# Second tile's transposes right behind the shared network, first expert gating ahead of the additions, nine scatters for ten

## The diff under test

The second slot tile's transposes move from behind the first tile's second up product to right behind the shared network's last early down product, and use PSUM bank 3 in place of 5. The first two copies of the shared result (`yT`, first half) go from VectorE to ScalarE. VectorE makes the second tile's columns before the additions, and the first tile's gating after the second of five additions. The two 64-row scatters of the last token tile become one of 128 rows: ScalarE copies the 64 rows to the other half of the partitions, and VectorE copies their positions, before the positions are announced.

```diff
@@ -295,6 +295,7 @@
         owner_ready = sem("owner_ready")
         xs_zero = sem("xs_zero")
         scattered = sem("scattered")
+        last_pair = sem("last_pair")
         pe_x = sem("pe_x")
         x_hi = sem("x_hi")
         x_col = sem("x_col")
@@ -397,7 +398,7 @@
             def load_rows(j):
                 sp.dma_start(xrow[:, j % X_RING, :], xs_dram[P * j:P * j + P, :]).then_inc(ld_xr[j % X_RING], 16)
 
-            sp.wait_ge(scattered, 16 * 2 * TILES)
+            sp.wait_ge(scattered, 16 * (2 * TILES - 1))
             for j in range(X_RING):
                 load_rows(j)
             for j in range(SLOT_TILES - X_RING):
@@ -767,11 +768,13 @@
 
             def x_transposes(j):
 
-                bank = 1 if j == 0 else 5
+                bank = (1, 3, 5)[min(j, 2)]
                 pe.wait_ge(ld_xr[j % X_RING], 16 * (j // X_RING + 1))
                 if j == 0:
                     pe.wait_ge(dve_h, EARLY - 1)
                 elif j == 1:
+                    pe.wait_ge(dve_h, EARLY)
+                elif j == 2:
                     pe.wait_ge(y_tok, 2)
                 else:
                     pe.wait_ge(x_col, j)
@@ -834,7 +837,8 @@
                     pe.wait_ge(y_first, 2)
                 elif t == 2:
                     pe.wait_ge(y_second, 2)
-                    pe.wait_ge(dve_h, EARLY)
+                elif t == 4:
+                    pe.wait_ge(x_col, 2)
                 for k in range(DC):
                     l = nc.tensor.transpose(ps[0:n, Y_BANK[t], P * k:P * k + P], yT[:, k, tcols(t)], ident[:, :])
                 l.then_inc(pe_yt, 1)
@@ -843,11 +847,11 @@
             pe.wait_ge(ld_we, 16 * EXPERTS)
             x_transposes(0)
             down(EARLY - 1)
+            x_transposes(1)
             expert_up(0, 0)
             shared_rows(0)
             shared_rows(1)
             expert_up(0, 1)
-            x_transposes(1)
             for t in range(2, TILES):
                 shared_rows(t)
             e_last, e_next = 0, expert_of(1)
@@ -1112,11 +1116,13 @@
                 if j >= 2:
                     act.wait_ge(pe_eu, 2 * (j - 1))
                 copy(xcol[0][:, j % 2, :, :],
-                     ps[:, 1 if j == 0 else 5, 0:D].rearrange("p (k n) -> p k n", k=DC)).then_inc(x_hi, 1)
+                     ps[:, (1, 3, 5)[min(j, 2)], 0:D].rearrange("p (k n) -> p k n", k=DC)).then_inc(x_hi, 1)
 
             weights_hi(0, 0)
             h2_hi(4)
             silu(0)
+            act.wait_ge(iota_ready, 3)
+            copy(hx[64:P, TILES - 1, 0:1 + D], hx[0:64, TILES - 1, 1:XW]).then_inc(last_pair, 1)
             for v in range(EARLY):
                 if v % 2 == 1 and v < EARLY - 1:
                     split12_hi(v // 2 + 2)
@@ -1133,9 +1139,12 @@
                 if v in (0, 2):
                     weights_hi(v // 2 + 1, v // 2 + 1)
             e_hi = W_RING
+            act.wait_ge(pe_dn, EARLY - 1)
+            for k in range(DC):
+                copy(yT[:, k, 0:HALF], ps[:, 4 + k, 0:HALF]).then_inc(y_first, 1)
+            columns_hi(1)
             act.wait_ge(pe_dn, EARLY)
             copy(yT[:, 0, HALF:TOK], ps[:, 6, 0:HALF]).then_inc(y_second, 1)
-            columns_hi(1)
 
             def expert_silu(j):
                 act.wait_ge(pe_eu, 2 * j + 1)
@@ -1600,12 +1609,14 @@
                 V.scalar_tensor_tensor(far_at, near, float(P), far, ALU.is_ge, ALU.mult).then_inc(placing, 1)
                 dve.wait_ge(placing, 7)
                 dve.wait_ge(nearing, 4)
-                V.tensor_tensor(pos[:, :].rearrange("p (i t) -> p i t", i=2), near_at, far_at, ALU.add).then_inc(pos_ready, 1)
+                V.tensor_tensor(pos[:, :].rearrange("p (i t) -> p i t", i=2), near_at, far_at, ALU.add).then_inc(placing, 1)
+                dve.wait_ge(placing, 8)
+                V.tensor_copy(pos[64:P, TILES - 1:TILES], pos[0:64, 2 * TILES - 1:2 * TILES]).then_inc(pos_ready, 1)
                 V.tensor_tensor(past[:], base[0:1, 1:EXPERTS].unsqueeze(1).broadcast_to([1, MORE, EXPERTS - 1]),
                                 firsts[0:1, :, :], ALU.is_le).then_inc(placing, 1)
-                dve.wait_ge(placing, 8)
+                dve.wait_ge(placing, 9)
                 V.tensor_reduce(turn[:], past[:], AX_X, ALU.add).then_inc(placing, 1)
-                dve.wait_ge(placing, 9)
+                dve.wait_ge(placing, 10)
                 V.tensor_copy(owner[:], turn[:]).then_inc(owner_ready, 1)
 
             def route_weights():
@@ -1688,9 +1699,6 @@
                                        ALU.min, ALU.min).then_inc(slot_ready, 1)
 
             columns(0)
-            dve.wait_ge(pe_dn, EARLY - 1)
-            for k in range(DC):
-                V.tensor_copy(yT[:, k, 0:HALF], ps[:, 4 + k, 0:HALF]).then_inc(y_first, 1)
             dve.wait_ge(pe_dn, EARLY)
             V.tensor_copy(yT[:, 1, HALF:TOK], ps[:, 7, 0:HALF]).then_inc(y_second, 1)
 
@@ -1726,15 +1734,17 @@
                 V.tensor_scalar(h[0:n, t, :], ps[0:n, ROW_BANK[t], 0:D], mv[0:n, t, 0:1], rstd[0:n, t:t + 1],
                                 ALU.subtract, ALU.mult).then_inc(y_done, 1)
 
-            dve.wait_ge(scattered, 16 * 2 * TILES)
+            columns(1)
+            dve.wait_ge(scattered, 16 * (2 * TILES - 1))
             y_add(0)
             y_add(1)
-            columns(1)
+            expert_hidden(0)
             for t in range(2, TILES):
                 y_add(t)
             weights_lo(2, 2, 1)
             for j in range(SLOT_TILES):
-                expert_hidden(j)
+                if j >= 1:
+                    expert_hidden(j)
                 if 1 <= j < SLOT_TILES - 1:
                     columns(j + 1)
                 if j >= 1:
@@ -1880,14 +1890,17 @@
 
             pool.wait_ge(diff_ready, 1)
             G.tensor_tensor(prb[:, :, 1:2].rearrange("p t a -> p (t a)"), euler[:], prb[:, :, 0:1].rearrange("p t a -> p (t a)"), ALU.pow).then_inc(exp_ready, 1)
+            pool.wait_ge(h2_ready, TILES)
             pool.wait_ge(xs_zero, 16)
             pool.wait_ge(pos_ready, 1)
-            pool.wait_ge(h2_ready, TILES)
-            for t in range(TILES):
+            for t in range(TILES - 1):
                 for i in range(2):
-                    n, c = TROWS[t], TILES * i + t
-                    G.indirect_dma_start(xs_flat, bass.IndirectOffsetOnAxis(pos[0:n, c:c + 1], 0),
-                                         hx[0:n, t, i:i + 1 + D], None).then_inc(scattered, 16)
+                    c = TILES * i + t
+                    G.indirect_dma_start(xs_flat, bass.IndirectOffsetOnAxis(pos[:, c:c + 1], 0),
+                                         hx[:, t, i:i + 1 + D], None).then_inc(scattered, 16)
+            pool.wait_ge(last_pair, 1)
+            G.indirect_dma_start(xs_flat, bass.IndirectOffsetOnAxis(pos[:, TILES - 1:TILES], 0),
+                                 hx[:, TILES - 1, 0:1 + D], None).then_inc(scattered, 16)
             for j in range(SLOT_TILES):
                 pool.wait_ge(slot_ready, j + 1)
                 pool.wait_ge(y_row, j + 1)
```

## The computation

```python
router = xf @ Wg
top_logits, idx = jax.lax.top_k(router, K)                      # K = 2 of E = 8
probs = jax.nn.softmax(top_logits, axis=-1)
w = jnp.zeros((n, E)).at[jnp.arange(n)[:, None], idx].add(probs)
h = silu(einsum('tc,ech->eth', xf, W1)) * einsum('tc,ech->eth', xf, W2)   # hidden 352
y = einsum('eth,ehc,te->tc', h, W3, w)
hs = silu(xf @ Ws1) * (xf @ Ws2)                                # shared, hidden 704
y = y + hs @ Ws3
h = layernorm(xf + y)
```

## Baseline

| what | value |
|---|---|
| measured, median of three | 318.57 us |
| the profiled execution's own time | 318.38 us |
| its span in the trace | 316.6 us |
| TensorE busy | 301.1 us (95%) |
| VectorE busy | 224.0 us (71%) |
| ScalarE busy | 166.7 us (53%) |
| GpSimd busy | 152.5 us (48%) |
| chain that ended last: TensorE / VectorE / DMA | 77% / 12% / 4% |
| granted TensorE clock, mean | 0.998 |

### Its profile

How to read it: one execution, slowest core, us unless ns; L and a number is a source line. 1 busy time by engine, 2 the same in 40 slices (tenths; PEclk the granted TensorE clock), 3 DMA queues, 4 the chain that set the end, 5 groups by cost and what they waited for, 6 DMA issues and landing times.

```text
span 316.6 us, 6583 instructions
## 1 busy us (share of the span) xinstructions
PE 301.1 (95%) x2295; PEld 288.3 (91%) x2295; DVE 224.0 (71%) x530; ACT 166.7 (53%) x374; POOL 152.5 (48%) x167
## 2 busy tenths in 40 slices
PE   6998999999999999999999999999988999999983
PEld 6888989999999999999999999889977999999972
DVE  2987587677577675777788866788859888885325
ACT  3852647555665556655555532456535788663300
POOL 2372327756956569465663665418701432222313
PEclk9999999999999999999999999999999999999999
DMA  7931697070430704306045001003421222220052
GB/s 245 309 114 51 185 285 299 6 267 5 140 136 0 275 1 137 137 0 207 1 162 211 29 0 36 0 2 118 149 68 37 68 83 69 68 70 34 35 162 78
DMA packets 17816, 33.85 MB, mean 107 GB/s; under 512 B 2780, under 2 KB 11548, under 8 KB 16764
## 3 DMA queue, kind: packets, MB, share of 16 engines
q1 hardware_dynamic: 16572, 30.21, 29.3%
q0 software_dynamic: 1216, 3.28, 2.8%
HBM read 26.91 MB, written 6.57 MB: 106 GB/s over the span
## 4 chain that ended last, share of the span: by engine, by line
PE 77%; DVE 12%; DMA 4%; issue 2%; ACT 2%; POOL 1%; SPq 1%; POOLq 0%; DVEq 0%
PE ps L418 18%; PE ps L419 16%; PE ps L420 16%; PE ps L826 7%; PE ps L549 6%; PE ps L520 5%; PE ps L572 2%; PE ps L428 2%; PE ps L815 2%; DMA region<-in_x 2%; DMA ygot<-result_scratch 1%; PE ps L779 1%; PE ps L534 1%; DMA result_scratch<-yrow,slot 1%; DVE bns L1218 1%
## 5 line engine op out<-in xcount | busy, mean ns | idle before, releaser
L1894 POOL DMA_INDIRECT result_scratch<-yrow,slot x16 | 18.5, 1155 | 53.9 <-DVE yrow L1708 53.9
L931 ACT ACTIVATE oT<-ps,cst 128x288 fp32r<-128x288 f32 x32 | 16.0, 501 | 45.0 <-PE ps L420 45.0
L418 PE MATMUL ps<-hT,qks 128*128 128x288 f32 x128 | 39.3, 307 | 0.0
L419 PE MATMUL ps<-hT,qks 128*128 128x288 f32 x128 | 37.7, 295 | 0.0
L420 PE MATMUL ps<-hT,qks 128*128 128x288 f32 x128 | 37.7, 294 | 0.0
L931 ACT ACTIVATE qkT<-ps 128x288 f32<-128x288 f32 x64 | 25.9, 411 | 18.0 <-PE ps L420 18.0
L1818 POOL TENSOR_TENSOR sqs<-sq 128x288 f32<-128x288 f32 x16 | 13.0, 810 | 40.9 <-ACT sq L999 40.8
L1657 DVE TENSOR_TENSOR weu<-we,weu 128x704 fp32r<-128x704 f32 x32 | 27.3, 888 | 0.6
L1810 POOL TENSOR_TENSOR prob<-prob,rsum 108x648 f32<-108x648 f32 x15 | 19.0, 1268 | 13.1 <-DVE rsum L1325 12.9
L418 PE MATMUL ps<-weu,xcol 128*128 128x352 f32 x64 | 24.9, 389 | 0.4 <-DVE xcol L1684 0.3
L1337 DVE SCALAR_TENSOR_TENSOR hx<-ps,rinv,hx 128x256 f32<-128x256 f32 (+1 forms) x40 | 18.6, 477 | 9.2 <-PE ps L420 7.1
(11 more groups left out here) (203 smaller groups left out, 950.4 us busy)
## 6 DMA issues: line engine op xcount, KB each, us to landing
we<-in_wexp SPq DMA_DIRECT2D x8, 1088.0 KB, 5.6
qk_raw<-in_wqk SPq DMA_DIRECT2D x8, 512.0 KB, 7.6
slot_scratch<-zero SPq DMA_DIRECT2D x1, 2064.0 KB, 10.9
xrow<-slot_scratch SPq DMA_DIRECT2D x16, 129.0 KB, 2.0
v_raw<-in_wv SPq DMA_DIRECT2D x8, 256.0 KB, 2.8
o_raw<-in_wo SPq DMA_DIRECT2D x8, 256.0 KB, 3.0
region<-in_x SPq DMA_DIRECT2D x4, 384.0 KB, 5.7
r<-in_w SPq DMA_DIRECT2D x5, 256.0 KB, 2.8
```

The costliest lines, as they stand in the source:

```text
L418: nc.tensor.matmul(o, lhs[0], rhs[0], start=first, stop=False)
L419: nc.tensor.matmul(o, lhs[0], rhs[1], start=False, stop=False)
L931: return nc.scalar.activation(o, i, ACT.Copy, scale=scale)
L1894: G.indirect_dma_start(ys_dram, bass.IndirectOffsetOnAxis(slot[:, j:j + 1], 0), yrow[:, j % 3, :], None, bounds_check=2 * TOK + SLOTS - 1) ...
```

## Measured

The kernel needs nearly the same time, 0.46% less.

The kernel after takes 317.76 us (median of 17 runs, 315.75 to 319.61), the kernel before, run beside it, 319.36 us (17 runs, 318.14 to 321.47). The ratio is 0.9954, with a 95% interval from 0.9933 to 0.9975: of 319.36 us that is 1.5 us less, with 0.8 to 2.1 us as the interval.

The account below looks back on a forecast made before the run. TensorE was taken to set the end, with VectorE limiting one tile: TensorE would go on at 240.9 against 242.58 us, gaining 1.7 us, from 318.57 to 316.9 us. Range 316.0 to 318.1 us in 8 of 10 cases.

Parts of the forecast that it names:

- TensorE sets the end from the third tile on: From the third tile on, each expert tile costs TensorE 3.77 us; time won before its first up product reaches the end whole.
- The gating at about 235.7 us: First tile's gating on VectorE: at about 235.7 us instead of 239.00, as the second tile's transposes fit before the first up product.
- The first hidden transposes: On TensorE, after the first gating: they can start near 237.2 us in place of 239.56.
- VectorE becomes the limit for one tile: After the first gating, VectorE's remaining work through the third tile's columns ends at 240.7 us; TensorE goes on at 240.9.
- The 0.39 us of waiting for the first rows go entirely: TensorE's wait for the first gathered rows, behind the scatters: rows come 0.8 us earlier, so all 0.39 us vanish.
- The sum: Whole kernel: TensorE goes on at 240.9 against 242.58 us, a gain of 1.7 us, from 318.57 to 316.9 us.
- The other side: Added copies delay the shared network's hidden values and VectorE's backlog reaches the fourth and fifth tile: 318.9 us; no separate chance.

## Review

### Why the prediction was nearly right, and where it missed

**The main cause.** VectorE is the queue through which the second and third expert tile have to pass. In the kernel before it stood idle for 1.01 us, waiting for the second tile's high columns, with the three last additions, a weight half and the first gating standing behind that wait; TensorE then stood idle for 1.12 us, waiting for the gating. The change starts this queue earlier: the wait for the columns is 0.18 us, and TensorE's wait for the gating is gone. The stretch from the first tile's transposes to the fourth tile's first up product fell from 14.28 to 12.90 us, by 1.38 us. That accounts for most of the measured 1.5 us (0.8 to 2.1).

**Which of the two moves did it.** Each does more than half of it by itself, in another way. With the early transposes kept and the gating put back behind the additions the stretch was 13.48 us; with an early gating, its SiLU moved ahead on ScalarE, and the transposes late, it was 13.42 us; with neither 14.26 us; with both 12.90 us. The early transposes take VectorE's wait away, the early gating fills it. Alone they give 0.78 and 0.84 us, together 1.36 us; that they share a part of one wait fits this, though no run separates that part. The move of two copies from VectorE to ScalarE is in all three kernels and was not tested alone.

**TensorE sets the end from the third tile on, so that what is won before it is kept.** Right from the fourth tile on: there TensorE takes 3.77 us from one tile to the next in both traces. From the third to the fourth tile it took 4.02 us in the kernel after, as the third tile's product started after a wait; so of 1.63 us won up to that product (8.88 us behind the first transposes in place of 10.51) 0.25 us were given back. The forecast put nothing down for that.

**The gating at about 235.7 us, which is 4.0 us behind the first transposes.** Nearly right: 4.15 us were measured, against 6.93 us before. The first hidden transposes, forecast 5.5 us behind them, came 5.50 us behind.

**VectorE becomes the limit for one tile.** Right as a mechanism: the third tile's up product waits for VectorE's columns, 0.41 us in the trace, and with 1.5 us of VectorE's work taken out of the queue the stretch fell by another 0.64 us. The size was off. From the gating's start to that up product the forecast added up the rows' lengths and some hops to 5.2 us, and the trace shows 4.73 us (242.52 less 237.79). About 0.3 us of the difference is that VectorE's records overlap: five rows of 4.98 us in sum lie within 4.67 us. The gating, for one, starts at 237.79 and lasts 0.52 us, and the next addition starts at 238.23, 0.08 us before its end. The Trainium skill, page "VectorE: DVE Perf Modes", section "The DRAIN you can't avoid", says that an operation that isn't held starts before the pipeline of the one ahead is empty; this trace agrees, with those 0.08 us.

**The 0.39 us of waiting for the first rows go entirely.** The wait went, but not all of its gain was kept. Nine scatters on the kernel before, with nothing else changed but the two copies that they need, brought the rows 0.83 us earlier, as forecast, and TensorE's wait for them disappeared. Yet the way of TensorE from the first up product behind the routing ranks to the first transposes shortened by only 0.24 us (21.58 to 21.34 us), and the time by 0.1% with an interval across zero. What the forecast left out of its sum is that VectorE's copy of positions also delays the shared network: it lasts 0.15 us, but the operation behind it starts 0.31 us later, and TensorE reached the transposes 0.31 us later. With ten scatters put back into the kernel after, and the copies gone, the way was 21.13 us against 21.12 us, and the time 317.50 us (ratio 0.9959, interval 0.9925 to 0.9992, against 0.9954). But there the ten scatters took only 13.89 us, and the rows came as early as with nine, so this run can't price the saved scatter. What a run shows of it is the quarter of a microsecond on the kernel before.

**The sum.** 1.7 us were forecast, 1.5 us measured; 1.38 us from the order and up to 0.24 us from the scatters add up to 1.6 us. The prediction put the order's part at 1.3 us (1.7 less 0.39). That the two are so close is in part luck: VectorE's queue was 0.47 us shorter than forecast, the gating 0.13 us later, the product after the wait 0.25 us dearer, and the rows gave 0.15 us less. The time itself, forecast at 316.9 us from a base of 318.57, came out at 317.76 us, mostly since the kernel before, run beside it, took 319.36 us. The prediction named the gating's place as the reason, and the wait of 1.01 us for the columns, which stood in the rows that it quoted, only as 0.4 us of work; yet with the gating put back the early transposes alone still gave 0.78 us.

**The other side.** ScalarE's copies and VectorE's copy of positions were feared to delay the shared network. VectorE's copy did: with the nine scatters and both copies on the kernel before, at full clock, the last hidden values came 0.31 us later (21.23 us behind the first up product after the ranks, in place of 20.92). The missing wait for the rows more than paid for it, so the way to the transposes was still 0.24 us shorter. In two executions in which the clock fell, one of the kernel after and one with ten scatters put back, the way was the same with the copies (21.12 us) and without (21.13 us). The backlog on VectorE ended with the third tile, where a run-on into the fourth and fifth had been feared.

**Why the span showed nothing.** Both profiled executions have a span of 316.6 us. That of the kernel after had its first input 1.01 us later and lost some 0.9 us to the clock in the routing stage, ahead of the moved transposes and gating. Neither is shown to belong to the change: in the eight traces the first load took 5.45 to 6.81 us, and the mean granted clock of single executions of the kernel before ranges from 0.984 to 1.000, that of the kernel after from 0.989 to 1.000.

### What to carry to other kernels

Read a wait together with the queue behind it: an engine that works in its program's order passes a wait of 1 us on to everything that stands behind it, so the gain lies either in making that wait end sooner or in placing ready work in front of it, and the two add up only in part (0.78 and 0.84 us alone, 1.36 us together). If an operation is moved forward on one engine, follow its producers too; an early gating whose SiLU stood behind a wait on another engine gained 0.05 us, and 0.84 us once the SiLU was moved. Price an added operation on every path behind it: a copy of 0.15 us held back VectorE's later work by 0.31 us, and the forecast had counted it only on the way of the rows. Where single executions differ by 1 us, judge a change of 1 us by distances inside each trace and by many runs, not by two spans.

### What was not expected of the hardware

In four of the eight traces the granted clock of TensorE fell in the routing stage to about half (0.50 to 0.65 in the window from 208 to 210 us), the lower of its two levels, 1.2 GHz, right behind sixteen small routing products and during the up products that follow them; in the other four, with the same instructions there, it stayed at 1.00. In the kernel after it cost some 0.9 us. Part came back: in the four traces with the spell TensorE took 21.11 to 21.13 us from the first up product behind the routing ranks to the first tile's transposes, and 21.34 us in the three traces with nine scatters and no spell. VectorE was further on than TensorE meanwhile: its first operation on the ranks started 0.04 us behind that product in the kernel after, and 0.27 us behind it in the kernel before.

In the run with the second tile's transposes at their old place and the gating early, VectorE waited 1.37 us for an operation whose inputs were there, because on ScalarE it stood behind one whose inputs were not. The Trainium skill, page "TensorE: Matmul & The Clock Gate", section "Architectural detail: the array is 16× 32×32, not 1× 128×128", says that ScalarE and VectorE take their instructions strictly in order; the trace agrees, since the SiLU ran right behind the columns (237.53 and 237.81 us), although its up product was done long before.

GpSimd's scatters of 128 rows took between 0.96 and 1.83 us each on the engine in the execution of the kernel after. Nine of them took 13.70 to 13.73 us in six traces, ten (two of 64 rows) 13.89 us in one kernel and 14.78 us in another.
